# Router logits formed tile by tile inside the preceding stages, adaptive-norm products beside a one-row softmax, and three instead of four feed-forward banks

**Trace summary.** The page is one execution under the profiler, slowest core; times in us unless marked ns, Lnnn a source line. Parts: engine busy times, 40 slices in busy tenths (PEclk is TensorE's granted clock), DMA queues, the critical chain, the costliest instruction groups (busy, mean ns, idle before and its releaser), DMA issues. The chain is left out here.

```text
span 2133.5 us, 29280 instructions
## 1 busy us (share of the span) xinstructions
PE 1853.7 (87%) x9983; PEld 1296.8 (61%) x9984; DVE 1214.4 (57%) x2730; ACT 752.6 (35%) x1777; POOL 106.6 (5%) x98
## 2 busy tenths in 40 slices
PE   1788879899857989899769999999997987999996
PEld 1333334365516778778547666666663446999996
DVE  6677754365665767667677666666663325333332
ACT  1255520444321444344334343444332312332221
POOL 0000000000000000000000000000000000233332
PEclk7899965999875999999989999999999995999998
DMA  5000000000141411112100000000007004122222
GB/s 153 30 1 1 1 1 14 11 1 1 51 127 62 139 39 60 39 39 59 42 1 1 1 1 1 0 0 1 1 1 275 1 21 143 28 34 34 35 34 62
DMA packets 51265, 82.48 MB, mean 39 GB/s; under 512 B 4161, under 2 KB 31047, under 8 KB 50838
## 3 DMA queue, kind: packets, MB, share of 16 engines
q1 hardware_dynamic: 43154, 70.82, 10.7%
q0 software_dynamic: 7488, 10.23, 3.1%
q10 hardware_dynamic: 532, 0.25, 0.1%
HBM read 71.34 MB, written 12.04 MB: 39 GB/s over the span
## 5 line engine op out<-in xcount | busy, mean ns | idle before, releaser
L1125 PE MATMUL bank<-tail_parts 128*128 128x512 f32 x2592 | 622.8, 399 | 47.5 <-DVE tail_parts L1532 17.3
L1125 PEld LDWEIGHTS bank<-tail_parts 128*128 128x128 f32 x2592 | 487.5, 191 | 162.3 <-issue 46.2
L1116 ACT ACTIVATE tail_parts<-arena 128x512 fp32r<-128x512 f32 (+1 forms) x241 | 125.4, 554 | 177.9 <-DVE arena L1547 139.2
L2454 ACT ACTIVATE arena<-bank,arena 128x128 f32<-128x128 f32 x312 | 89.3, 369 | 207.8 <-PE bank L2427 107.0
L2427 PE MATMUL bank<-arena,tail_experts 128*128 128x128 f32 x1248 | 145.7, 275 | 0.0
L2427 PEld LDWEIGHTS bank<-arena,tail_experts 128*128 128x128 f32 x1248 | 142.5, 192 | 0.1
L1749 PE MATMUL bank<-arena 128*128 128x512 f32 x256 | 124.5, 612 | 8.6 <-DVE arena L1894 8.6
L1823 ACT ACTIVATE arena<-bank 32x128 f32<-32x128 f32 x256 | 68.8, 269 | 162.7 <-PE bank L1775 158.0
L396 PE MATMUL bank<-arena 128*64 128x384 f32 x512 | 97.9, 503 | 29.4 <-ACT arena L401 29.4
L2478 DVE COPY tail_experts<-arena 128x2048 f32 x39 | 47.9, 1228 | 107.2 <-PE bank L2427 107.2
L1809 ACT ACTIVATE arena<-bank,arena 128x512 f32<-128x512 f32 x128 | 87.9, 689 | 55.7 <-PE bank L1125 50.6
(11 more groups left out here) (324 smaller groups left out, 2660.7 us busy)
## 6 DMA issues: line engine op xcount, KB each, us to landing
arena<-router_weights SPq DMA_DIRECT2D x32, 512.0 KB, 4.9
arena<-in_L_ffn_W_dram SPq DMA_DIRECT2D x16, 512.0 KB, 8.2
arena<-in_L_ffn_W_dram SPq DMA_DIRECT2D x8, 1024.0 KB
arena<-in_L_cond_qkv_w_dram SPq DMA_DIRECT2D x1, 6144.0 KB, 23.0
arena<-in_x_dram SPq DMA_DIRECT2D x2, 1024.0 KB, 11.0
arena<-in_L_ffn_w_gate_up_dram SPq DMA_DIRECT2D x1, 2048.0 KB, 18.9
arena<-in_L_ffn_we_dram SPq DMA_DIRECT2D x1, 2048.0 KB, 10.5
tail_experts<-in_L_cond_ffn_w_dram SPq DMA_DIRECT2D x2, 1024.0 KB, 6.3
```

Source lines behind the costliest of these rows:

```text
L1116: return nc.scalar.activation(high, x, ACT.Copy) if by_act else nc.vector.tensor_copy(high, x)
L1125: last = nc.tensor.matmul(to, w(a, k), x(b, k), start=start and k == 0 and i == 0, stop=stop and k == chunks - 1 and i == 2)
L2454: nc.scalar.activation(to[:, a, :], of[:, a * P:(a + 1) * P], ACT.Gelu, bias=m.biasB[:, bass.ds(e * HC + (at + a), 1)]).then_inc(out, 1)
```

**Old kernel.**

| what | us |
|---|---|
| median of 3 runs | 2138.76 (2136.54 to 2139.05) |
| the profiled execution, its own time | 2135.27 |
| its span, first to last instruction | 2133.5 |
| TensorE busy over the span | 1853.7 (87%) |
| VectorE busy over the span | 1214.4 (57%) |

**Task.**

```python
# block 2, mixing: softmax over 8 groups of a sequence, projection, layernorm
keys = keys / rms * rms_weight
attn = softmax(einsum('bnh,h->bn', keys, cond_2048[1]))
x2 = layernorm(x + einsum('bsh,kh->bsk', attended, Wo)) * ln_gamma + ln_beta
# block 2, experts: 16 experts, the best 4 of each token
probs = softmax(x2 @ w_router)                     # 256 -> 16
# block 3, conditioning
ada = timestep_embed @ ada_w + ada_b               # 256 -> 1536: shift1, scale1, gate1, shift2, scale2, gate2
x = x + gate1 * attention(ln(x) * (1 + scale1) + shift1)
x3 = x + gate2 * (gelu((ln(x) * (1 + scale2) + shift2) @ ffn_w1 + ffn_b1) @ ffn_w2 + ffn_b2)
# block 3, experts: 8 experts, the best 2 of each token
gate_weights = softmax(x3 @ Wg + bg)               # 256 -> 8
...
```

**Change tried.** Router 2: the logits of a tile are formed in the mixing stage, in bank 0, two steps behind the layernorm. `phase_router` only selects and turns round (into banks 4 to 7). The adaptive-norm products go from `phase_router` to the mixing stage, after the scores and ahead of the wait for the softmax, into banks 2 and 3. Router 3: the gate's weights are loaded ahead of the feed-forward weights, the logits of tile n-1 are formed in the feed-forward of tile n ahead of its second product, the last tile's at the stage's end. Bank 0 holds these logits, so that the first product rotates over banks 1 to 3.

```diff
--- before.py
+++ after.py
@@ -1162,7 +1162,7 @@
     sp.dma_start(m.wr2, w.L2_ffn_w_router.rearrange("(k p) n -> p k n", p=P)).then_inc(m.ld_mix2, 16)
 
 
-def phase_mix2(nc, m, xT, yT, load_next):
+def phase_mix2(nc, m, xT, yT, load_next, ada_products):
 
     sem, bank = m.sem, m.bank
     c = carver(m.arena, ZONE)
@@ -1187,6 +1187,16 @@
     ln = layernorm(nc, m, 0, lambda n: tokens(yT, n), bufs, bank[6:8])
     groups = lambda v: v.rearrange("p (b n) -> p b n", n=NB2)
     spread = lambda v: v.unsqueeze(2).to_broadcast([1, B, NB2])
+    routed = sem("router_logits")
+
+    def route(pe, n):
+        pe.wait_ge(s.out, n + 1)
+        for i in range(n * TILE // P, (n + 1) * TILE // P):
+            for k in range(KD):
+                last = nc.tensor.matmul(bank[0][:, i * E2:(i + 1) * E2], yT[:, k, i * P:(i + 1) * P], m.wr2[:, k, :],
+                                        start=k == 0, stop=k == KD - 1)
+        if n == NT - 1:
+            last.then_inc(routed, 1)
 
     with nc.Block() as block:
         @block.tensor
@@ -1212,6 +1222,7 @@
             for k in range(KD):
                 last = nc.tensor.matmul(bank[5][0:1, :], qw[:, k:k + 1], keys[:, k, :], start=k == 0, stop=k == KD - 1)
             last.then_inc(s.scores, 1)
+            ada_products(pe)
             pe.wait_ge(s.attn, 1)
             nc.tensor.matmul(bank[0][:, :], m.ones[0:1, :], row[4], start=True, stop=True).then_inc(s.attn_bcast, 1)
             pe.wait_ge(s.attended, 1)
@@ -1220,13 +1231,15 @@
                     last = nc.tensor.matmul(bank[1][:, g * B:(g + 1) * B], woT[:, k, g * P:(g + 1) * P], attT[:, k, :],
                                             start=k == 0, stop=k == KD - 1)
             last.then_inc(s.proj, 1)
-            for n in range(NT + 1):
+            for n in range(NT + 2):
                 if n < NT:
                     if n % 2 == 0:
                         pe.wait_ge(s.added, n // 2 + 1)
                     ln.pe(pe, n)
-                if n:
+                if 0 < n <= NT:
                     ln.pe_var(pe, n - 1)
+                if n >= 2:
+                    route(pe, n - 2)
 
         @block.sync
         def _(sp):
@@ -1377,7 +1390,7 @@
     return s
 
 
-def phase_router(nc, m, name, yT, wr, ld, ld_count, experts, top, factor, normalize, bias, at, cwT=None, beside_pe=None, beside_dve=None):
+def phase_router(nc, m, name, experts, top, factor, normalize, at, beside_dve):
 
     sem, bank = m.sem, m.bank
     c = carver(m.arena, at)
@@ -1385,24 +1398,15 @@
     turn = 0
     logits = bank[0][:, 0:NSUB * experts].rearrange("p (i e) -> p i e", i=NSUB)
     r = router(nc, m, turn, logits, experts, top, c, factor, normalize, ready)
-    cwT = c(N, parts=experts) if cwT is None else cwT
+    cwT = c(N, parts=experts)
     dram = nc.dram_tensor(name + "_weights", (experts, N), FP32, kind="Internal").ap()
 
     with nc.Block() as block:
         @block.tensor
         def _(pe):
-            wait(pe, ld, ld_count)
-            for i in range(NSUB):
-                if bias is not None:
-                    nc.tensor.matmul(logits[:, i, :], m.ones[0:1, :], bias, start=True, stop=False)
-                for k in range(KD):
-                    last = nc.tensor.matmul(logits[:, i, :], yT[:, k, i * P:(i + 1) * P], wr[:, k, :],
-                                            start=k == 0 and bias is None, stop=k == KD - 1)
-            last.then_inc(ready, 1)
-            beside_pe(pe)
             pe.wait_ge(r.done, turn + 1)
             for i in range(NSUB):
-                last = nc.tensor.transpose(bank[1 + i // 4][0:experts, (i % 4) * P:(i % 4 + 1) * P], r.weights[:, i, :], m.ident)
+                last = nc.tensor.transpose(bank[4 + i // 4][0:experts, (i % 4) * P:(i % 4 + 1) * P], r.weights[:, i, :], m.ident)
                 if i % 4 == 3:
                     last.then_inc(turned, 1)
 
@@ -1416,7 +1420,7 @@
             beside_dve(dve)
             for j in range(NT):
                 dve.wait_ge(turned, turn * NT + j + 1)
-                nc.vector.tensor_copy(cwT[:, j * TILE:(j + 1) * TILE], bank[1 + j][0:experts, :]).then_inc(turned_out, 1)
+                nc.vector.tensor_copy(cwT[:, j * TILE:(j + 1) * TILE], bank[4 + j][0:experts, :]).then_inc(turned_out, 1)
 
         @block.sync
         def _(sp):
@@ -1590,7 +1594,9 @@
 
     c = carver(m.arena, TAIL_AT)
     m.ffn_w1, m.ffn_w2 = c(KD, MLP3), c(MLP3 // P, D)
-    m.ld_ffn3 = m.sem("ld_ffn3")
+    m.ld_ffn3, m.ld_gate3 = m.sem("ld_ffn3"), m.sem("ld_gate3")
+    sp.dma_start(m.wg3, w.L3_ffn_Wg.rearrange("(k p) n -> p k n", p=P)).then_inc(m.ld_gate3, 16)
+    sp.dma_start(m.bg3, w.L3_ffn_bg.unsqueeze(0).to_broadcast([P, E3])).then_inc(m.ld_gate3, 16)
     for to, src in ((m.ffn_w1, w.L3_cond_ffn_w1), (m.ffn_w2, w.L3_cond_ffn_w2)):
         sp.dma_start(to, src.rearrange("(k p) n -> p k n", p=P)).then_inc(m.ld_ffn3, 16)
 
@@ -1618,7 +1624,7 @@
         pe.wait_ge(ld, 16)
         for g in range(12):
             for k in range(KD):
-                last = nc.tensor.matmul(bank[5 + g // 6][:, (g % 6) * B:(g % 6 + 1) * B], ada_w[:, k, g * P:(g + 1) * P],
+                last = nc.tensor.matmul(bank[2 + g // 6][:, (g % 6) * B:(g % 6 + 1) * B], ada_w[:, k, g * P:(g + 1) * P],
                                         m.condT[:, k, :], start=k == 0, stop=k == KD - 1)
         last.then_inc(s_mm, 1)
 
@@ -1626,7 +1632,7 @@
         dve.wait_ge(s_mm, 1)
         b = BIAS_A["ada"]
         for h in range(2):
-            nc.vector.tensor_tensor(m.ada[:, 6 * h:6 * h + 6, :], bank[5 + h][:, 0:6 * B].rearrange("p (g b) -> p g b", g=6),
+            nc.vector.tensor_tensor(m.ada[:, 6 * h:6 * h + 6, :], bank[2 + h][:, 0:6 * B].rearrange("p (g b) -> p g b", g=6),
                                     m.biasA[:, b + 6 * h:b + 6 * h + 6].unsqueeze(2).to_broadcast([P, 6, B]),
                                     ALU.add).then_inc(s_out, 1)
         dve.wait_ge(s_out, 2)
@@ -1957,8 +1963,18 @@
         sem("ffn3_" + k) for k in (
             "mod", "up", "hid", "down", "gated", "out"))
     ln = layernorm(nc, m, 1, lambda n: tokens(yT, n), bufs, bank[6:8])
-    UB, O = bank[0:4], bank[4:6]
+    UB, O = bank[1:4], bank[4:6]
     per = TILE // T
+    m.routed3 = sem("ffn3_logits")
+
+    def route(pe, n):
+        pe.wait_ge(s.out, 2 * n + 2)
+        for i in range(n * TILE // P, (n + 1) * TILE // P):
+            for k in range(KD):
+                last = nc.tensor.matmul(bank[0][:, i * E3:(i + 1) * E3], yT[:, k, i * P:(i + 1) * P], m.wg3[:, k, :],
+                                        start=k == 0, stop=k == KD - 1)
+        if n == NT - 1:
+            last.then_inc(m.routed3, 1)
 
     with nc.Block() as block:
         @block.sync
@@ -1976,13 +1992,17 @@
                 if n == 0:
                     pe.wait_ge(m.ld_ffn3, 32)
                 for c0 in range(MC):
-                    wait(pe, s.hid, n * MC + c0 - 3)
+                    wait(pe, s.hid, n * MC + c0 - 2)
                     for k in range(KD):
-                        last = nc.tensor.matmul(UB[c0 % 4][:, :], m.ffn_w1[:, k, c0 * P:(c0 + 1) * P], ym[n % 2][:, k, :],
+                        last = nc.tensor.matmul(UB[(n * MC + c0) % 3][:, :], m.ffn_w1[:, k, c0 * P:(c0 + 1) * P], ym[n % 2][:, k, :],
                                                 start=k == 0, stop=k == KD - 1)
                     last.then_inc(s.up, 1)
                 if n + 1 < NT:
                     ln.pe_var(pe, n + 1)
+                if n == 0:
+                    pe.wait_ge(m.ld_gate3, 32)
+                else:
+                    route(pe, n - 1)
                 pe.wait_ge(s.hid, (n + 1) * MC)
                 wait(pe, s.out, 2 * n)
                 for k in range(KD):
@@ -1990,6 +2010,7 @@
                         last = nc.tensor.matmul(O[k][:, :], m.ffn_w2[:, c0, k * P:(k + 1) * P], hid[:, c0, :],
                                                 start=c0 == 0, stop=c0 == MC - 1)
                 last.then_inc(s.down, 1)
+            route(pe, NT - 1)
 
         @block.scalar
         def _(act):
@@ -2002,7 +2023,7 @@
                     if c0 == 0:
                         wait(act, s.down, n)
                     b = BIAS_A["ffn1"] + c0
-                    nc.scalar.activation(hid[:, c0, :], UB[c0 % 4][:, :], ACT.Gelu, bias=m.biasA[:, b:b + 1]).then_inc(s.hid, 1)
+                    nc.scalar.activation(hid[:, c0, :], UB[(n * MC + c0) % 3][:, :], ACT.Gelu, bias=m.biasA[:, b:b + 1]).then_inc(s.hid, 1)
                 if n + 1 < NT:
                     ln.act_std(act, n + 1)
 
@@ -2056,6 +2077,7 @@
     m.taken, m.given = (c(SLOT_TILES).bitcast(I32) for _ in range(2))
     m.slot_share = c(SLOT_TILES)
     m.tile_expert = c(SLOT_TILES, parts=1).bitcast(I32)
+    m.wg3, m.bg3 = c(KD, E3), c(E3)
     assert c.place[0] <= WL2
 
 
@@ -2107,7 +2129,6 @@
     rest = [c(BIAS3, parts=E3), bsrc]
     c = carver(m.arena, M3_W3 + EARLY * H3 // P * D)
     part = [c(BIAS3, dtype=BF16, parts=E3) for _ in range(3)]
```

(23 more changed lines are left out.)

**Effect.** The kernel now needs 0.86% less time.

The changed kernel takes 2119.05 us (median of 4 runs, 2118.09 to 2124.62); before, 2138.91 us (4 runs). The ratio is 0.9914 with a 95% interval of 0.9899 to 0.9928, so 15 to 22 us are gone. The profiled execution of the changed kernel is its slowest run, 2124.62 us with a span of 2122.8 us.

What follows compares the result with a forecast made beforehand. A serial chain (last tile, 64 short products, VectorE's selection) was taken to bound both routers, TensorE the feed-forward. Net -7.4 us at router 2 and -5.4 at router 3 with feed-forward gave about -13: 2126 us, between 2119 and 2134.

Steps and rivals of the forecast that it cites:

- a serial chain: Both routers: every engine waits for last tile, 64 short products, then VectorE's selection; exposing only the last tile's saves 10.3 us at router 2.
- 2 us for the layernorm: Mixing stage: given back where VectorE sets a tile's 6.8 us and TensorE needs 5.8 at full clock, about 10 at low.
- 0.5 for the adaptive-norm products: Mixing stage: given back for fitting 10.48 us of products at the low clock into an 8.94 us gap, partly at full clock.
- 0.4 for the Exp table: Mixing stage and router 2: 0.4 us given back because the Exp table is loaded in the open.
- -7.4 us: Mixing stage and router 2: net change, about 10.3 us saved less 0.4, 0.5 and 2 given back.
- 5.6 us for the logits of three tiles: Feed-forward, bound by TensorE: three tiles' router 3 products at 0.117 us each add 5.6 us.
- 0.9 for a filled wait: Feed-forward: 0.9 us off the added products, where they fill the wait for the last gelu.
- 2 us for three banks: Feed-forward: fourth chunk of tiles 1 and 2 waits for a gelu about 1 us later than the bank is wanted.
- The way to a slower kernel: Few-column products pull down the feed-forward's clock, about 15 us beyond the sum, 4 more in the layernorm: 2145 us; slower 0.05.
- -12 us: Router 3: about 9.8 us saved ahead of the logits plus most of the 2.47 us Exp table wait; -5.4 net with feed-forward.
- Its terms: Router 3: load wait of 6.38 us and 10.3 of 13.82 us go; bias load and split now stand ahead of the logits.
- -13 us: Whole kernel: sum of net -7.4 us for router 2 and net -5.4 us for router 3 with the feed-forward.

Runs made afterwards that it cites:

- block 3 alone: Changed kernel with mixing stage and router 2 as before, keeping early gate weights, router 3's logits by tile and three banks; 2132.02 us, ratio 0.9977.

**Why the prediction came close, and where its sum was off.**

The main cause of the gain is that VectorE no longer stands idle behind a batch of 64 short products ahead of either selection. By the traces router 2's stretch is 9.5 us shorter and router 3's 12.1 us, and the feed-forward gives 5.7 us of it back: -15.9 us.

**Router 2.** The prediction said that a serial chain bounds both routers: VectorE idle for 14.2 us while 64 short products run, of which only the last tile's need stay. This is what happened: the idle time is 3.98 us, and the first product of block 2's experts comes 9.5 us earlier after the start of the mixing stage (97.3 instead of 106.8 us). With the change made in block 2 alone, block 3 as before, the kernel took 2127.49 instead of 2137.91 us.

**What router 2 gives back.** The prediction took off 2 us for the layernorm, 0.5 for the adaptive-norm products and 0.4 for the Exp table, and had -7.4 us. The layernorm gave back nothing: there a tile's 16 products took 1.96 and 1.85 us, not 3.5, because they ran at the full level of the clock (0.93 on average over the layernorm, 0.85 before). VectorE kept its pace: its last step began 70.8 us after the stage's start in both kernels. The adaptive-norm products cost nothing either; the broadcast behind them came 28.3 us after the stage's start, 28.2 before. So the 2 us for the layernorm is the term that was mis-sized: it measured 0. The Exp wait came as said: VectorE waited 0.83 us for it instead of 0.48.

**The adaptive-norm products.** The prediction gave their move no gain. With these products put back beside router 2's selection and the rest of the change kept, the stretch took 97.2 us instead of 97.3: they are hidden in either place, ending 0.3 us ahead of the selection's end although they take 10.47 us there and 5.57 us beside the softmax.

**Feed-forward.** The prediction charged 5.6 us for the logits of three tiles less 0.9 for a filled wait, and 2 us for three banks, 6.7 together. Measured 5.7: with three banks as the only change the feed-forward grew by 1.4 us, 0.7 in each of two tiles, and the logits add 4.3. They put off the product behind them by 1.70 us a tile, 5.1 us in all, less the 0.78 us that TensorE waited for the last tile's gelu in the kernel before and that they fill. The way to a slower kernel that the prediction named, products of few columns pulling down the clock of the feed-forward, did not occur: the clock stayed 1.00 over the stretch. The bursts there were of 1.85 us each, between long products. The same 64 products on end, behind the last down product, began at 1.00 and were at 0.50 before they ended.

**Router 3.** The prediction had -12 us; measured -12.1 (45.0 instead of 57.0 us). Its terms hold: the logits now wait for the experts' bias instead of the products. The bias's load is issued at 1756.54 us, the bias is in use at 1757.98 and split by 1759.8, while the last product ended at 1756.26. VectorE's program has the split ahead of the logits' addition, which does not use the split. The addition ahead of the split, or the bias loaded in an earlier stage, may be worth up to 3 us, less what the Exp table's load would then leave in the open (an estimate, from the products' end at 1756.26 and the addition at 1759.81 us); neither was tried. The Exp wait fell from 2.47 to 0.38 us. On the Exp table the Trainium skill, page "ScalarE: Activation LUTs", section "What ACT_TABLE_LOAD costs", gives about 1283 ns for a load and about 1380 ns of drain. The trace agrees on the load, 1.28 us, and shows no drain: in the kernel before, ScalarE's work ahead of the load ended at 1772.60 us, the load at 1773.89, and the Exp began at 1773.91. In the changed kernel the load ended at 1759.82 us and the Exp's input was there at 1760.73.

**But forming the logits tile by tile within the feed-forward is not what pays.** With all four tiles' products formed behind the last down product, the gate's weights still loaded ahead, the feed-forward and router 3 together took as long as in the changed kernel (191.9 us each, in two traces that both began the feed-forward at the low clock), and the kernel 2118.52 us against 2117.65. In block 3 the main cause is that the products run at once behind the feed-forward instead of behind a barrier and a load. Before, they started 6.4 us after the last down product (3.3 us to the issue of the gate's load at 1753.89, 3.1 us for that load) and took 13.8 us at the low clock; started at once they took 10.6 us. From the last down product to the logits that is 14.0 us instead of 20.3: about 6.4 us of waiting and 3.2 us of products less, and 3.5 us of block start, bias load and split more, which now stand behind the products; the Exp wait is 2.1 us shorter too. Taking the products of three tiles into the feed-forward shortens router 3's stretch by 4.3 us more and costs 4.3 us in the feed-forward. No run has the products behind the last down product with four banks kept, which may save the 1.4 us of the three banks.

**The sum.** The prediction had -13 us, 2126; the stretches give -15.9 us, 2 us of it from the layernorm and 1 from the feed-forward. The medians give -19.9 us (interval -21.6 to -15.4), and -19.4 (-23.5 to -15.2) when the changed kernel was run again. Both intervals hold 16 us. The part of block 2 alone gave -10.4 and that of block 3 alone -5.9, together -16.3. A like-for-like pair of traces is the kernel before, 2133.5 us, and the one with the adaptive-norm products put back, 2117.5 us, whose untouched stretches agree within 0.4 us: 16.0 us. The trace of the kernel before is of a quick execution, 3.6 us below the median that the 19.9 us are counted from. The clock in the first 100 us of block 3's experts, before, changed, and with the products put back:

```profile
1810.66:1910.66 100.00, 97.20 (x736) 91.51 (x737) 35.05 (x51) 29.99 (x101) 30.07 (x24) 0.97 0.19 32
```

```profile
1797.59:1897.59 100.00, 97.20 (x721) 91.51 (x722) 34.55 (x50) 29.92 (x101) 29.92 (x23) 0.95 0.18 32
```

```profile
1794.57:1894.57 100.00, 97.20 (x736) 91.51 (x737) 35.08 (x51) 29.93 (x101) 30.04 (x24) 0.97 0.18 32
```

The same instructions were granted 0.95 in one execution and 0.97 in the two others, and that stretch is 325.2 us long against 322.8 and 322.9; in the other five traces it is 324.3 to 324.8. The stretch from block 2's experts to the feed-forward is 929.1 to 933.3 us. Such differences come and go in kernels that leave the stretches alone. They can hold the 3 to 4 us between the traces and the medians, but no trace shows it of the median runs, so that part of the gain stays open. The 2119.05 us lie 0.05 us inside the predicted range of 2119 to 2134. The mechanism held, with the gain 2 us too small for the layernorm and 1 for the feed-forward; that the remaining 3 to 4 us left the time just inside and not just outside is luck.

**What to carry to other kernels.**

Look for stages that begin with a batch of short products while the engine that needs them stands idle, and count from the last work of the stage before: start what does not need the last tile right behind it, with its weights already loaded, inside the same block. Whether the products then went between those of a TensorE-bound stage or behind them made no difference here, as they were paid for in either place; beside a VectorE-bound stage, the layernorm, they were free (its last step began 70.8 us after the stage's start with and without them). The move of work that was hidden in either place was worth nothing. Two traces of the same kernel tell how much of a small gain is the clock: here the feed-forward alone differed by 1.4 us between them.

**What the runs showed of the hardware.**

The adaptive-norm products took 5.57 us where products of 512 columns ran right before them (granted clock 1.00 from 597 to 603 us), and 10.47 us when they stood at the start of the router's block, behind a tile's logits at the low clock. Short products (16 and 64 columns) were at the 1.2 GHz level for 24 us on end in the kernel before, with TensorE busy throughout (24.12 of the 24.16 us from 649.64 to 673.80 us, granted clock 0.50), which I had weighed as a danger for the feed-forward. There 1.85 us of them at a time, between long products, ran at the full clock and left it at 1.00. Of the 10.6 us of them on end behind the feed-forward a part ran at the full clock and the rest at the low one, 0.65 on average: 1.00 from 1745.88 to 1748 us and 0.50 from 1750 to 1756.5 us. The clock fell while TensorE was busy throughout, so the danger was a real one for longer batches. The Trainium skill, page "TensorE: Matmul & The Clock Gate", section "What's actually happening", has the low clock as the default and activity as what releases it. The trace agrees where long products ran before, and differs for the 24 us of short ones, which stayed at 0.50, and for the batch behind the feed-forward, which fell to 0.50.

An 8 KB load of the bias was in use 1.44 us after its issue as the first load of its block (1756.54 to 1757.98 us), and 2.41 us after it as the third in the kernel before (1754.82 to 1757.23 us). The products end 0.3 us before that load is issued, which is why the load and the split now stand last ahead of router 3's logits.
